# The first attention's weights and tables sent behind X, into the buffers of Y and Z

## The chip, the core and the metric

The kernel runs on one core of one Trainium2 chip. The metric is the device time of one execution in microseconds (us). A core has five engines that run side by side and wait for one another through semaphores: TensorE (PE in the rows; PEld is its weight load), VectorE (DVE), ScalarE (ACT), GpSimd (POOL) and SyncE (SP). A "q" behind an engine's name (SPq) means its instruction queue. Here all bulk transfers are issued by SP.

## What is computed

The program is a chain of four layers on x of shape 16 x 256 x 128, each added to x after a normalisation: an attention with 16 heads of 8 channels, a windowed attention with a GELU layer (twice), a state-space layer, and a SiLU layer. The change touches the first only, cut here to what matters:

```python
def _L0_attn_ref(x, Wq, Wk, Wv, Wo):
    q = (x @ Wq.T).reshape(B, S, H, dk).transpose(0, 2, 1, 3)
    k = (x @ Wk.T).reshape(B, S, H, dk).transpose(0, 2, 1, 3)
    v = (x @ Wv.T).reshape(B, S, H, dk).transpose(0, 2, 1, 3)
    ...
    q = _rope(q, sin, cos)
    k = _rope(k, sin, cos)
    scores = jnp.einsum('bhqd,bhkd->bhqk', q, k) / jnp.sqrt(jnp.float32(dk))
    rel = -jnp.abs(pos[:, None] - pos[None, :])
    scores = scores + slopes[None, :, None, None] * rel[None, None]
    attn = jax.nn.softmax(scores, axis=-1)
    out = jnp.einsum('bhqk,bhkd->bhqd', attn, v)
    return out.transpose(0, 2, 1, 3).reshape(B, S, D) @ Wo.T
```

Here x is the layer's input, already normalised per row.

## The kernel before

**Buffers.** X, Y and Z each hold the whole activation as 32 tiles of 128 rows by 128 channels: X is the running sum, Z the layer's output, Y a copy that the window attention reads. In the first two stages Y is not used at all; Z is first written when the attention's first batch entry is finished (line 519), and Y in the seam behind the attention (lines 283, 299 and 314).

**Stages.** The work is a row of stages, each with its own semaphores; at the end of a stage they are cleared and all engines meet at a barrier. In the first stage (lines 205 to 243) SP sends X in four quarters, each with its own semaphore (line 215), and waits for all four (line 217); VectorE takes statistics of each row of X as the quarters land (line 226), and ScalarE and VectorE turn them into the scale RSTD and offset NMR of each row (lines 182 to 199). POOL builds the identity matrix for the transposes. Then comes the attention, then a seam (normalise Z, add to X, take statistics), and so on.

**The attention** (`attention`, lines 381 to 680) walks over 16 batch entries. For each there is a preparation in eight steps n and eight quads (a quad is four heads on one half of the rows). The queue of each engine is written out by hand: in each of eight steps an engine does a quad of the current entry and one step of the preparation of the next. Four turns are written out as straight code ahead of a loop over pairs of entries (`run`, line 420), so the first entry's preparation is straight code in which `i` is the integer 0; the loop has one pass for two entries.

The preparation of an entry is a chain over the engines: ScalarE makes the normalised tile `a_xn` (line 485, n = 0; for the first entry it waits until POOL has cleared `a_VM`, line 454); TensorE transposes it (608, n = 1); VectorE copies it to `a_xT` (542); TensorE multiplies by the weights for q, k and v in `a_w` (614, 618, 622, n = 2 and 3); VectorE multiplies q and k by the table `a_rope` into `a_rot` (547, twice, n = 2 and 3); POOL adds the halves into `a_qk` (461, twice); ScalarE takes the rounded part `a_qk_high` (497) and VectorE the rest `a_qk_low` (551, n = 5); TensorE spreads both over the array rows with the 0/1 matrices `a_copies` (635, n = 6 and 7). A quad then computes scores (647), adds distances from `a_dist` and finds the least (563), takes the exponential (508), divides on POOL (467), transposes (658) and weighs (670).

**Loads.** When the first stage is over, SP sends nine transfers (lines 444 to 448: six weight matrices into `a_w`, 64 KB each, `a_rope` of 512 KB, `a_dist` of 256 KB, `a_copies_in` of 1024 KB), all on the one semaphore `w_in`, waits for all of them, and then sends the weights of the later stages (`load_weights`, lines 346 to 378). VectorE and TensorE wait for the same semaphore as the first thing in the stage:

```python
@block.vector
def _(e):
    e.wait_ge(S["w_in"], 144)
    e.tensor_copy(copies[:, :, :, :], copies_in[:, :, :, :]).then_inc(S["copies_ready"], 1)
...
@block.tensor
def _(e):
    e.wait_ge(S["w_in"], 144)
    e.wait_ge(S["copies_ready"], 1)
```

The copy on line 536 turns the table into the rounded type that the matmuls of line 635 read. It has 2048 elements in each partition, from SBUF to SBUF.

Of the kernel before, what the change touches and what calls it, by code (L numbers as in the profile page):

```python
# [21 lines left out]
P = 128  # L22
BATCH, SEQ, DIM = 16, 256, 128
TPB = SEQ // P
# [72 lines left out]
def flat(ap):  # L97
    return ap.rearrange("p a c -> p (a c)")


def build(nc, d, out):
    ctx = ExitStack()
    def sb(name, shape, dt=F32):
        return ctx.enter_context(nc.sbuf_tensor(name, shape, dt))
# [8 lines left out]
    @contextmanager  # L113
    def stage():
        stage_semaphores.append([])
        yield
        nc.clear_and_free_semaphores(stage_semaphores.pop())
        nc.all_engine_barrier()

    with ctx:  # L120
        X = sb("X", [P, NT, DIM])
        Z = sb("Z", [P, NT, DIM])
        Y = sb("Y", [P, NT, DIM])
# [12 lines left out]
        def wait_alone(e, semaphore, value):  # L136


            if e.engine not in passed:
                passed[e.engine] = nc.alloc_semaphore(name=f"passed_{len(passed)}")  # L140
            e.wait_ge(semaphore, value)
            e.sem_inc(passed[e.engine], 1)

        def past(e, semaphore, value, alone=False):

            if not (isinstance(value, int) and value <= 0):
                (wait_alone if alone else lambda e, s, v: e.wait_ge(s, v))(e, semaphore, value)
# [54 lines left out]
        GROUP = 4  # L202


        with stage(), nc.Block() as block:
            ident_zero, ident_made, stat_done = sem("ident_zero"), sem("ident_made"), sem("stat_done")
            NLOAD = 4
            x_in = [sem(f"x_in_{c}") for c in range(NLOAD)]
            norm = Norm("x")

            @block.sync
            def _(e):
                for c in range(NLOAD):
                    part = slice(c * NT // NLOAD, (c + 1) * NT // NLOAD)
                    e.dma_start(X[:, part, :], xv[:, part, :]).then_inc(x_in[c], 16)
                for c in range(NLOAD):
                    e.wait_ge(x_in[c], 16)

            @block.vector
            def _(e):  # L220
                for c in range(NLOAD):
                    e.wait_ge(x_in[c], 16)
                    with e.Fori(c * NT // NLOAD // GROUP, (c + 1) * NT // NLOAD // GROUP) as i:
                        for t in range(GROUP):
                            k = bass.ds(i * GROUP + t, 1)
                            e.bn_stats(flat(STAT[:, k, :]), flat(X[:, k, :])).then_inc(stat_done, 1)
                e.wait_ge(stat_done, NT)
                norm.vector(e)

            @block.scalar  # L230
            def _(e):
                e.preload_act_table_set("natural_log_exp_and_others")
                e.wait_ge(ident_made, 1)
                norm.scalar(e)

            @block.gpsimd
            def _(e):
                e.memset(ident[:, :], 0.0).then_inc(ident_zero, 1)
                e.memset(EPS[:, 0:1], LN_EPS)
                e.memset(EPS[:, 1:2], 1e-24)  # L240
                e.wait_ge(ident_zero, 1)
                e.affine_select(out=ident[:, :], in_=ident[:, :], compare_op=ALU.not_equal, fill=1.0,
                                base=0, pattern=[[-1, P]], channel_multiplier=1).then_inc(ident_made, 1)
# [137 lines left out]
        def attention():  # L381
            with ExitStack() as c:
                def tb(name, shape, dt=F32):
                    return c.enter_context(nc.sbuf_tensor(name, shape, dt))
                W = tb("a_w", [P, 6, P])
                rope = tb("a_rope", [P, 4, SEQ])
                dist = tb("a_dist", [P, TPB, SEQ])
                copies_in = tb("a_copies_in", [P, 4, 4, P])
                copies = tb("a_copies", [P, 4, 4, P], F32R)
                xn = tb("a_xn", [P, TPB, P])  # L390
                xT = tb("a_xT", [P, SEQ])
# [8 lines left out]
                MN = tb("a_min", [P, 2, 32])  # L400
                SM = tb("a_sum", [P, 2, 32])
                OT = tb("a_oT", [P, SEQ])
                names = ("w_in copies_ready vm_zero xn_ready xT_psum xT_ready q_psum k_psum v_psum rot_q rot_k qk_ready "
                         "high_ready low_ready vm_ready x_psum x_even x_odd s_psum s_moved p_ready pT_psum pT_even pT_odd pv_done "
                         "ri_ready n_ready oT_ready z_psum z_ready stat_done").split()
                S = {n: sem("a_" + n) for n in names}
# [34 lines left out]
                with nc.Block() as block:  # L441
                    @block.sync
                    def _(e):
                        for n, name in enumerate(["wq", "wqr", "wk", "wkr", "wv", "wo0"]):
                            e.dma_start(W[:, n, :], d[name]).then_inc(S["w_in"], 16)
                        e.dma_start(rope[:, :, :], d["rope"]).then_inc(S["w_in"], 16)
                        e.dma_start(dist[:, :, :], d["dist"]).then_inc(S["w_in"], 16)
                        e.dma_start(copies_in[:, :, :, :], d["copies"]).then_inc(S["w_in"], 16)
                        e.wait_ge(S["w_in"], 144)
                        load_weights(e)  # L450

                    @block.gpsimd
# [79 lines left out]

                    @block.vector
                    def _(e):
                        e.wait_ge(S["w_in"], 144)
                        e.tensor_copy(copies[:, :, :, :], copies_in[:, :, :, :]).then_inc(S["copies_ready"], 1)

                        def prepare(i, u, n):
                            if n == 1:
                                e.wait_ge(S["xT_psum"], i + 1)  # L540
                                past(e, S["v_psum"], i)
                                e.tensor_copy(xT[:, :], ps[:, XBANK, 0:SEQ]).then_inc(S["xT_ready"], 1)
                            for at, x, ready, psum in ((2, 0, "rot_q", "q_psum"), (3, 1, "rot_k", "k_psum")):
                                if n == at:
                                    e.wait_ge(S[psum], i + 1)
                                    past(e, S["qk_ready"], i * 2)
                                    e.tensor_tensor(rot[:, x, :, :].rearrange("p a t -> p (a t)"), ps[:, XBANK + 1 - x, :],
                                                    rope[:, 2 * x:2 * x + 2, :].rearrange("p a t -> p (a t)"), ALU.mult).then_inc(S[ready], 1)
                            if n == 5:
                                e.wait_ge(S["high_ready"], i + 1)  # L550
                                e.tensor_tensor(QKl[:, :, :].rearrange("p a t -> p (a t)"), QK[:, :, :].rearrange("p a t -> p (a t)"),
                                                QKh[:, :, :].bitcast(F32).rearrange("p a t -> p (a t)"), ALU.subtract).then_inc(S["low_ready"], 1)
                            if n in (6, 7):
                                s = 2 * (n - 6)
                                e.wait_ge(S["x_psum"], i * 4 + s + 1)
                                past(e, S["s_psum"], (i - 1) * NQ)
                                e.tensor_copy(QKX[:, u, s, :, :].rearrange("p a t -> p (a t)"), ps[:, XBANK, :]).then_inc(S["x_even"], 1)

                        def move(i, u, q):
                            past(e, S["p_ready"], 4 * (i * NQ + q - 1))  # L560
                            wait_alone(e, S["s_psum"], i * NQ + q + 1)
                            for j, g, r, h in heads(q):
                                e.tensor_tensor_reduce(SBS[:, q % 2, j, :], ps[:, SBANK + j % 2, j // 2 * SEQ:(j // 2 + 1) * SEQ], dist[:, quads[q][1], :],  # L563
                                                       2.0 ** (-8.0 * h / AH), 3.0e38, ALU.add, ALU.min,
                                                       accum_out=MN[:, u, 4 * q + j:4 * q + j + 1]).then_inc(S["s_moved"], 1)
# [31 lines left out]

                    @block.tensor
                    def _(e):
                        e.wait_ge(S["w_in"], 144)  # L600
                        e.wait_ge(S["copies_ready"], 1)

                        def prepare(i, u, n):
                            if n == 1:
                                e.wait_ge(S["xn_ready"], i * TPB + TPB)
                                past(e, S["x_even"], i * 2)
                                for t in range(TPB):
                                    ins = e.transpose(ps[:, XBANK, t * P:(t + 1) * P], xn[:, t, :], ident[:, :])
                                ins.then_inc(S["xT_psum"], 1)
# [1258 lines left out]
```

## Time and profile before

| what | value |
|---|---|
| runs | 1995.26, 1986.44, 1995.75 us; median 1995.26 |
| the profiled execution, its own time | 1994.92 us |
| its span, first to last instruction | 1993.1 us |
| busy: PE / PEld / DVE / ACT / POOL | 1605.1 / 1201.1 / 1572.7 / 1441.4 / 1163.8 us |
| mean granted clock of TensorE | 0.932 of full speed |

The rows come from one execution, recorded by the hardware profiler. Times in the timeline count from the span's start. A row of the timeline has the start, the duration, engine, line of the kernel, operation, and what it writes and reads ("out<-in"), how often (x4), and in brackets how long the engine had been idle and what ended that. Where several instructions are merged into one row, the duration is that of all together. The granted clock (PEclk) is TensorE's, as a share of full speed; it has two levels, and a value between them is a mean over the stretch. "issue" in brackets means that nothing that the profile shows was waited for. An engine that sits idle off the chain that sets the end costs nothing by itself.

### The profile page before, as it was taken

Reading aid. Unit: us, or ns where it says so; the run is one execution under the profiler, and the core shown is the slowest. Engines: PE = TensorE matmul, PEld = TensorE weight load, DVE = VectorE, ACT = ScalarE, POOL = GpSimd, SP = SyncE. Lnnn points to the kernel's source line nnn. Section 1 sums busy time; section 2 is a strip of 40 time slices with the busy share of each in tenths; the row PEclk is TensorE's granted clock in tenths of the full one; section 3 lists DMA queues with packets and bytes.
Section 4 is the critical chain, followed back from the end, with each engine's and each line's share of the span. In section 5 each row is a group of like instructions: output and inputs, shape, how many; then the busy total and the mean of one; then the engine's idle time right before and its main releaser. Section 6 shows DMA issues by size and latency. Waiting matters only on the chain. (4 is left out here: it accounts for less than half of the span.)

```text
span 1993.1 us, 44907 instructions
## 1 busy us (share of the span) xinstructions
PE 1605.1 (81%) x12188; PEld 1201.1 (60%) x12188; DVE 1572.7 (79%) x4356; ACT 1441.4 (72%) x4477; POOL 1163.8 (58%) x1700
## 2 busy tenths in 40 slices
PE   3888888884699999987899999895967777777576
PEld 2666666663366666676466666684645555555365
DVE  4887777787699999844799999666769999999844
ACT  2997888897477777733577777545878788888645
POOL 1665555565567777632577777531048888888501
PEclk8998989997799999989899999997989899999888
DMA  5100000000000000000000000000044444444001
GB/s 164 26 2 2 1 2 1 1 1 2 1 1 0 0 0 0 1 1 1 1 2 0 0 0 0 1 1 0 8 121 132 118 124 126 126 126 127 22 13 42
DMA packets 47606, 64.78 MB, mean 33 GB/s; under 512 B 8948, under 2 KB 21472, under 8 KB 47328
## 3 DMA queue, kind: packets, MB, share of 16 engines
q1 hardware_dynamic: 47456, 63.19, 11.4%
q14 instruction: 106, 0.87, 0.2%
q8 instruction: 44, 0.72, 0.1%
HBM read 60.55 MB, written 2.62 MB: 32 GB/s over the span
## 5 line engine op out<-in xcount | busy, mean ns | idle before, releaser
L785 POOL TENSOR_SCALAR w_probs<-w_probs,w_sum 128x192 f32<-128x192 f32 (+1 forms) x512 | 251.9, 512 | 188.9 <-DVE w_sum L919 187.8
L467 POOL TENSOR_SCALAR a_probs<-a_probs,a_sum 128x256 f32<-128x256 f32 x512 | 242.9, 496 | 173.0 <-DVE a_sum L569 172.9
L1507 POOL TENSOR_TENSOR Y<-m_b_rows,m_du 128x1024 f32<-128x1024 f32 x128 | 300.7, 2365 | 56.0 <-PE ps L1673 39.0
L836 ACT ACTIVATE w_probs<-w_scores,w_min 128x192 f32<-128x192 f32 (+1 forms) x512 | 212.1, 417 | 105.9 <-DVE w_min L913 105.0
L508 ACT ACTIVATE a_probs<-a_scores,a_min 128x256 f32<-128x256 f32 x512 | 253.7, 501 | 22.0 <-DVE a_min L563 22.0
L1551 ACT ACTIVATE ps<-m_dt,m_A 128x255 f32 (+1 forms) x512 | 217.4, 471 | 30.3 <-DVE Y L1599 30.0
L563 DVE CUSTOM_DVE_ANT_0 a_scores<-ps,a_dist 128x256 f32<-128x256 f32 x512 | 186.4, 420 | 61.0 <-PE ps L647 35.2
L775 POOL TENSOR_TENSOR w_rs<-w_qk,w_xpos 128x256 f32<-128x256 f32 x256 | 207.3, 840 | 33.4 <-DVE w_qk L889 30.7
L965 PE MATMUL ps<-w_qkv,w_hT 128*128 128x512 f32 x384 | 199.9, 658 | 5.1 <-DVE w_hT L876 5.1
L1673 PE MATMUL ps<-Y,ident 128*128 128x256 f32 x512 | 138.5, 418 | 54.1 <-DVE Y L1605 54.1
L658 PE MATMUL ps<-ident,a_probs 128*128 128x128 f32 x1024 | 149.9, 286 | 11.3 <-POOL a_probs L467 5.3
L1599 DVE TENSOR_TENSOR_SCAN Y<-ps,Y 128x1024 f32<-128x1024 f32 x64 | 145.8, 2279 | 6.2 <-ACT ps L1551 6.2
L1599 DVE TENSOR_TENSOR_SCAN ps<-ps,Y 128x1024 f32<-128x1024 f32 x64 | 145.9, 2280 | 2.7 <-ACT ps L1551 2.7
L913 DVE CUSTOM_DVE_ANT_0 w_scores<-ps,w_mask 128x192 f32<-128x192 f32 (+1 forms) x512 | 135.0, 319 | 15.5 <-issue 5.7
L1673 PEld LDWEIGHTS ps<-Y,ident 128*128 128x128 f32 x512 | 100.3, 206 | 77.4 <-DVE Y L1605 41.5
L658 PEld LDWEIGHTS ps<-ident,a_probs 128*128 128x128 f32 x1024 | 119.2, 146 | 28.9 <-POOL a_probs L467 8.0
L1565 ACT ACTIVATE m_weighed<-ps,m_c_turned 128x256 f32<-128x256 f32 x256 | 106.7, 467 | 33.0 <-issue 21.9
L965 PEld LDWEIGHTS ps<-w_qkv,w_hT 128*128 128x128 f32 x384 | 72.5, 203 | 83.7 <-issue 74.1
L1653 PE MATMUL ps<-ident,Y 128*128 128x128 f32 x512 | 85.9, 292 | 42.4 <-ACT m_weighed L1565 20.1
L998 PE MATMUL ps<-w_kT,w_qT 64*128 64x192 f32 (+1 forms) x1024 | 106.7, 328 | 16.4 <-ACT w_kT L827 15.2
L1023 PE MATMUL ps<-w_probsT,w_v 128*64 128x128 f32 x1536 | 112.1, 281 | 2.4 <-DVE w_probsT L925 2.4
L1009 PEld LDWEIGHTS ps<-ident,w_probs 128*128 128x128 f32 x768 | 89.7, 142 | 37.1 <-issue 31.0
(204 smaller groups left out, 4116.3 us busy)
## 6 DMA issues: line engine op xcount, KB each, us to landing
m_b_rows<-m_bc_rows SPq DMA_DIRECT2D x128, 256.0 KB, 4.3
m_c_rows<-m_bc_rows SPq DMA_DIRECT2D x64, 256.0 KB, 3.2
X<-in_x SPq DMA_DIRECT2D x4, 512.0 KB, 6.8
out_x<-X SPq DMA_DIRECT2D x8, 256.0 KB, 2.7
w_qkv<-in_wqkv SPq DMA_DIRECT2D x2, 768.0 KB, 4.3
a_copies_in<-in_copies SPq DMA_DIRECT2D x1, 1024.0 KB, 6.2
g_w<-in_w SPq DMA_DIRECT2D x2, 341.0 KB
a_rope<-in_rope SPq DMA_DIRECT2D x1, 512.0 KB, 3.9
```

Source lines behind the costliest of these rows:

```text
L467: e.tensor_scalar(pr, pr, SM[:, u, 4 * q + j:4 * q + j + 1], 1.0, ALU.mult, ALU.mult).then_inc(S["n_ready"], 1)
L508: e.activation(PR[:, q % 4, j, :], SBS[:, q % 2, j, :], ACT.Exp, scale=-1.0, bias=MN[:, u, 4 * q + j:4 * q + j + 1], accum_out=SM[:, u, 4 ...
L563: e.tensor_tensor_reduce(SBS[:, q % 2, j, :], ps[:, SBANK + j % 2, j // 2 * SEQ:(j // 2 + 1) * SEQ], dist[:, quads[q][1], :], 2.0 ** (-8.0 ...
L658: ins = e.transpose(ps[:, TBANK + half, at:at + P], PR[:, q % 4, j, kb * P:(kb + 1) * P], ident[:, :])
L775: e.tensor_tensor(dst[:, :, x, :], src[:, :, 1 - x, :], tab[:, x, :].unsqueeze(1).to_broadcast([P, FH, FD // 2]), ALU.mult)\
L785: e.tensor_scalar(pr, pr, SM[:, m, s, j:j + 1], 1.0, ALU.mult, ALU.mult).then_inc(S["n_ready"], 1)
L836: e.activation(PR[:, t, s, j, to:to + n], SBS[:, s, j, 0:n], ACT.Exp, scale=-1.0, bias=MN[:, m, s, j:j + 1], accum_out=SM[:, m, s, j:j + 1 ...
L965: return e.matmul(ps[:, QBANK + n, :], hT[:, m // 2, at:at + P], wqkv[:, n * INNER:(n + 1) * INNER], start=True, stop=True)
L1507: e.tensor_tensor(HB[:, k % NH, :, :, :], BB[:, k, :, :].unsqueeze(2).to_broadcast([P, PN, CH, SEQ]), DU[:, m, :, :].unsqueeze(1).to_broad ...
L1551: e.activation(decay(k)[:, at + 1:at + SEQ], DT[:, ch, bass.ds(i, 1), 1:SEQ].rearrange("p a s -> p (a s)"), ACT.Exp, scale=A[:, ch, n:n + ...
L1599: e.tensor_tensor_scan(h, decay(k), hb, 0.0, ALU.mult, ALU.add).then_inc(R["h_ready"], 1)
L1673: ins = e.matmul(ps[:, ABANK, ch * SEQ:(ch + 1) * SEQ], ident[:, :], HB[:, k % NH, n, ch, :], start=(k == VECTOR[0] and n == 0 and ch == 0 ...
```

## The change

The nine transfers move from the attention's SP queue into the first stage's, directly behind the four of X. They land in parts of Y (weights, rope table, distances) and of Z (the table of copies), so the four tiles of their own go. One semaphore becomes four, never cleared: `w_in` for the six weights, `rope_in`, `dist_in`, `table_in`. Each is waited for in the straight code of the first entry, where the data are first read: TensorE waits for the weights at n = 2 and for the copied table at n = 6; VectorE waits for the rope table at its first `a_rot`, for the distances at its first quad, and for the table at n = 4, where the copy now stands. SP waits for all four before `load_weights`.

```diff
@@ -202,6 +202,15 @@
         GROUP = 4
 
 
+
+
+        free, free_z = (t[:, :, :].rearrange("p t d -> p (t d)") for t in (Y, Z))
+        W = free[:, 0:6 * P].rearrange("p (a n) -> p a n", a=6)
+        rope = free[:, 6 * P:6 * P + 4 * SEQ].rearrange("p (a s) -> p a s", a=4)
+        dist = free[:, 6 * P + 4 * SEQ:6 * P + 4 * SEQ + TPB * SEQ].rearrange("p (t s) -> p t s", t=TPB)
+        copies_in = free_z[:, 0:16 * P].rearrange("p (a b n) -> p a b n", a=4, b=4)
+        w_in, rope_in, dist_in, table_in = (nc.alloc_semaphore(name="a_" + n) for n in ("w_in", "rope_in", "dist_in", "table_in"))
+
         with stage(), nc.Block() as block:
             ident_zero, ident_made, stat_done = sem("ident_zero"), sem("ident_made"), sem("stat_done")
             NLOAD = 4
@@ -213,6 +222,11 @@
                 for c in range(NLOAD):
                     part = slice(c * NT // NLOAD, (c + 1) * NT // NLOAD)
                     e.dma_start(X[:, part, :], xv[:, part, :]).then_inc(x_in[c], 16)
+                for n, name in enumerate(["wq", "wqr", "wk", "wkr", "wv", "wo0"]):
+                    e.dma_start(W[:, n, :], d[name]).then_inc(w_in, 16)
+                e.dma_start(rope[:, :, :], d["rope"]).then_inc(rope_in, 16)
+                e.dma_start(dist[:, :, :], d["dist"]).then_inc(dist_in, 16)
+                e.dma_start(copies_in[:, :, :, :], d["copies"]).then_inc(table_in, 16)
                 for c in range(NLOAD):
                     e.wait_ge(x_in[c], 16)
 
@@ -382,10 +396,6 @@
             with ExitStack() as c:
                 def tb(name, shape, dt=F32):
                     return c.enter_context(nc.sbuf_tensor(name, shape, dt))
-                W = tb("a_w", [P, 6, P])
-                rope = tb("a_rope", [P, 4, SEQ])
-                dist = tb("a_dist", [P, TPB, SEQ])
-                copies_in = tb("a_copies_in", [P, 4, 4, P])
                 copies = tb("a_copies", [P, 4, 4, P], F32R)
                 xn = tb("a_xn", [P, TPB, P])
                 xT = tb("a_xT", [P, SEQ])
@@ -400,7 +410,7 @@
                 MN = tb("a_min", [P, 2, 32])
                 SM = tb("a_sum", [P, 2, 32])
                 OT = tb("a_oT", [P, SEQ])
-                names = ("w_in copies_ready vm_zero xn_ready xT_psum xT_ready q_psum k_psum v_psum rot_q rot_k qk_ready "
+                names = ("copies_ready vm_zero xn_ready xT_psum xT_ready q_psum k_psum v_psum rot_q rot_k qk_ready "
                          "high_ready low_ready vm_ready x_psum x_even x_odd s_psum s_moved p_ready pT_psum pT_even pT_odd pv_done "
                          "ri_ready n_ready oT_ready z_psum z_ready stat_done").split()
                 S = {n: sem("a_" + n) for n in names}
@@ -441,12 +451,9 @@
                 with nc.Block() as block:
                     @block.sync
                     def _(e):
-                        for n, name in enumerate(["wq", "wqr", "wk", "wkr", "wv", "wo0"]):
-                            e.dma_start(W[:, n, :], d[name]).then_inc(S["w_in"], 16)
-                        e.dma_start(rope[:, :, :], d["rope"]).then_inc(S["w_in"], 16)
-                        e.dma_start(dist[:, :, :], d["dist"]).then_inc(S["w_in"], 16)
-                        e.dma_start(copies_in[:, :, :, :], d["copies"]).then_inc(S["w_in"], 16)
-                        e.wait_ge(S["w_in"], 144)
+                        e.wait_ge(w_in, 96)
+                        for semaphore in (rope_in, dist_in, table_in):
+                            e.wait_ge(semaphore, 16)
                         load_weights(e)
 
                     @block.gpsimd
@@ -532,9 +539,6 @@
 
                     @block.vector
                     def _(e):
-                        e.wait_ge(S["w_in"], 144)
-                        e.tensor_copy(copies[:, :, :, :], copies_in[:, :, :, :]).then_inc(S["copies_ready"], 1)
-
                         def prepare(i, u, n):
                             if n == 1:
                                 e.wait_ge(S["xT_psum"], i + 1)
@@ -542,10 +546,15 @@
                                 e.tensor_copy(xT[:, :], ps[:, XBANK, 0:SEQ]).then_inc(S["xT_ready"], 1)
                             for at, x, ready, psum in ((2, 0, "rot_q", "q_psum"), (3, 1, "rot_k", "k_psum")):
                                 if n == at:
+                                    if isinstance(i, int) and i == 0:
+                                        e.wait_ge(rope_in, 16)
                                     e.wait_ge(S[psum], i + 1)
                                     past(e, S["qk_ready"], i * 2)
                                     e.tensor_tensor(rot[:, x, :, :].rearrange("p a t -> p (a t)"), ps[:, XBANK + 1 - x, :],
                                                     rope[:, 2 * x:2 * x + 2, :].rearrange("p a t -> p (a t)"), ALU.mult).then_inc(S[ready], 1)
+                            if n == 4 and isinstance(i, int) and i == 0:
+                                e.wait_ge(table_in, 16)
+                                e.tensor_copy(copies[:, :, :, :], copies_in[:, :, :, :]).then_inc(S["copies_ready"], 1)
                             if n == 5:
                                 e.wait_ge(S["high_ready"], i + 1)
                                 e.tensor_tensor(QKl[:, :, :].rearrange("p a t -> p (a t)"), QK[:, :, :].rearrange("p a t -> p (a t)"),
@@ -558,6 +567,8 @@
 
                         def move(i, u, q):
                             past(e, S["p_ready"], 4 * (i * NQ + q - 1))
+                            if isinstance(i, int) and i == 0 and q == 0:
+                                e.wait_ge(dist_in, 16)
                             wait_alone(e, S["s_psum"], i * NQ + q + 1)
                             for j, g, r, h in heads(q):
                                 e.tensor_tensor_reduce(SBS[:, q % 2, j, :], ps[:, SBANK + j % 2, j // 2 * SEQ:(j // 2 + 1) * SEQ], dist[:, quads[q][1], :],
@@ -597,10 +608,11 @@
 
                     @block.tensor
                     def _(e):
-                        e.wait_ge(S["w_in"], 144)
-                        e.wait_ge(S["copies_ready"], 1)
-
                         def prepare(i, u, n):
+                            if n == 2 and isinstance(i, int) and i == 0:
+                                e.wait_ge(w_in, 96)
+                            if n == 6 and isinstance(i, int) and i == 0:
+                                e.wait_ge(S["copies_ready"], 1)
                             if n == 1:
                                 e.wait_ge(S["xn_ready"], i * TPB + TPB)
                                 past(e, S["x_even"], i * 2)
```

## Rows read from the trace of the kernel before

**Rows 1.** Who TensorE waited for, 17 to 45 us: total us, times, longest us
```profile
PE ps L608 <- DVE a_copies L536: 29.1, 1, 29.1
```

**Rows 2.** Timeline, 0 to 31 us: start us, duration us, instructions [idle before, releaser]
```profile
0.75 4.13 SPq L215 DMA_DIRECT2D X<-in_x  x4
...
12.60 0.98 DVE L226 BATCH_NORM_STATS2 STAT<-X  x4 [0.20 <-issue]
...
16.61 0.19 DVE L190 SCALAR_TENSOR_TENSOR NMR<-NMR,RSTD 128x32 f32<-128x32 f32 x1 [0.71 <-ACT RSTD L199]
17.76 0.34 SPq L445 DMA_DIRECT2D a_w<-in_wq  x1
17.77 1.80 POOL L454 MEMSET a_VM<- 128x2048 f32 x1 [16.28 <-POOLq L118]
...
19.60 0.88 ACT L485 ACTIVATE a_xn<-X,NMR,RSTD 128x128 f32<-128x128 f32 x2 [3.02 <-POOL a_VM L454]
...
21.47 0.43 SPq L448 DMA_DIRECT2D a_copies_in<-in_copies  x1
...
27.72 1.23 DVE L536 CAST a_copies<-a_copies_in 128x2048 fp32r<-128x2048 f32 x1 [10.92 <-DMA a_copies_in<-in_copies]
...
29.05 0.66 PE L608 MATMUL ps<-ident,a_xn 128*128 128x128 f32 x2 [29.05 <-DVE a_copies L536]
```

**Rows 3.** SP's waits for X, line 217: nanoseconds min/median/max, first and last start us
```profile
L217 SPq EVENT_SEMAPHORE  x2: 17/22/28, 8.7 to 10.3; - x2
```

**Rows 4.** Timeline, 30 to 37 us: the first iteration's preparation, all engines
```profile
30.23 2.08 PE L614 MATMUL ps<-a_xT,a_w 128*128 128x256 f32 x4 [0.52 <-DVE a_xT L542]
...
34.05 0.69 DVE L547 TENSOR_TENSOR a_rot<-ps,a_rope 128x512 f32<-128x512 f32 x1 [1.02 <-PE ps L618]
...
34.82 0.72 POOL L461 TENSOR_TENSOR a_qk<-a_rot 128x256 f32<-128x256 f32 x1 [0.98 <-DVE a_rot L547]
...
36.23 0.69 DVE L551 TENSOR_TENSOR a_qk_low<-a_qk,a_qk_high 128x512 fp32r<-128x512 f32 x1 [1.50 <-ACT a_qk_high L497]
...
36.98 0.39 PE L635 MATMUL ps<-a_qk_high,a_copies 128*128 128x256 f32 x1 [2.22 <-DVE a_qk_low L551]
```

**Rows 5.** Timeline, 415 to 417 us: VectorE, and POOL beside it
```profile
415.55 0.69 DVE L551 TENSOR_TENSOR a_qk_low<-a_qk,a_qk_high 128x512 fp32r<-128x512 f32 x1 [0.58 <-ACT a_qk_high L497]
...
415.65 0.94 POOL L467 TENSOR_SCALAR a_probs<-a_probs,a_sum 128x256 f32<-128x256 f32 x1
...
416.57 0.48 POOL L467 TENSOR_SCALAR a_probs<-a_probs,a_sum 128x256 f32<-128x256 f32 x1
```

**Rows 6.** SP's DMA issues (timeline): first and last of `load_weights`
```profile
27.72 0.33 SPq L348 DMA_DIRECT2D w_qkv<-in_wqkv  x1
...
63.21 0.43 SPq L378 DMA_DIRECT2D m_D<-in_d_skip  x1
```

**Rows 7.** Stretches between starts of the loop's passes, and the fill's: busy us by engine, granted clock
```profile
core 0: us, PE busy (x) PEld busy (x) DVE busy (x) ACT busy (x) POOL busy (x), PEclk, DMA share, GB/s
116.61:170.47 53.86, 45.80 (x538) 34.64 (x536) 42.55 (x179) 46.10 (x165) 33.15 (x68) 1.00 0.01 3
170.47:227.86 57.39, 48.65 (x516) 36.85 (x516) 42.93 (x179) 46.22 (x165) 33.16 (x68) 0.91 0.01 2
227.86:283.80 55.94, 47.53 (x516) 35.92 (x516) 42.49 (x179) 46.22 (x165) 33.15 (x68) 0.94 0.00 1
...
340.81:398.16 57.35, 48.84 (x516) 36.91 (x516) 42.66 (x179) 46.21 (x164) 33.15 (x68) 0.91 0.00 1
...
38.00:51.60 13.60, 10.57 (x40) 7.49 (x39) 8.28 (x39) 10.07 (x36) 4.29 (x10) 0.50 0.42 126
```

**Rows 8.** Timeline: line 614 at two granted clocks, and a pass's start
```profile
46.26 2.08 PE L614 MATMUL ps<-a_xT,a_w 128*128 128x256 f32 x4
...
170.47 0.88 ACT L485 ACTIVATE a_xn<-X,NMR,RSTD 128x128 f32 x2 [3.45 <-issue]
...
403.88 1.13 PE L614 MATMUL ps<-a_xT,a_w 128*128 128x256 f32 x4
```

## Prediction

> **What bounds the kernel now.** I read first TensorE's waits around the start of the first attention [rows 1]. TensorE's longest wait there is 29.1 us, up to its first matmul, and it ends with the copy of `a_copies` on VectorE (line 536); the timeline [rows 2] then shows VectorE idle for 10.92 us ahead of that copy, until a transfer, `a_copies_in`, had landed. Read together they say: one engine waits for a copy, the copy for a DMA, and nothing on TensorE runs before. The same rows show why the DMA is late. SP issues X at 0.75 us, then nothing until 17.76, when the first stage is over; from there nine transfers leave one after the other, the last at 21.47, and the copy starts at 27.72. All other inputs of the first matmul were ready long before: VectorE ends the first stage's statistics at 16.61 + 0.19 = 16.80, POOL clears `a_VM` from 17.77 to 19.57, and ScalarE, which waits for that, has both `a_xn` tiles done at 19.60 + 0.88 = 20.48. So between 20.48 and 29.05 all compute engines but VectorE (1.23 us of copy) stand still. Nothing has been started that could fill this gap later: the whole attention sits behind the first transpose, and the passes of its loop follow one another at 53.9 to 57.4 us each with ScalarE busy for 46 of them [rows 7], so no slack in it would swallow a late start.
>
> **The change, part by part.**
>
> *Transfers moved ahead.* Nine DMA instructions leave SP's queue behind the barrier and enter it behind the four of X. Four X issues end at 0.75 + 4.13 = 4.88; the nine took 17.76 to 21.47 + 0.43 = 21.90, so 4.14 us [rows 2]. SP would be done at about 9.0, then waits for X, whose last quarter lands at 10.3 [rows 3], and reaches the barrier long before VectorE at 16.80: nothing on that path. The data took 27.72 - 17.76 = 9.96 us from first issue to the last landing. Even if all of it runs strictly after X, it has landed by 10.3 + 9.96 = 20.3. The first reader of the weights would be line 614 at 30.23 - 8.5 = 21.7, of the rope table the first `a_rot` behind it, of `copies_in` the moved copy at 34.74 - 8.5 = 26.2 [rows 4]. So I cost all four new waits at nothing; their cover is at least 1.4 us for the weights, which leave first, and more for the others. A wait that is already satisfied is a queue entry of the size of the ones on line 217, 17 to 28 ns [rows 3]; three go to VectorE and two to TensorE where three stood before, so below 0.1 us net, left at zero.
>
> *The wait of TensorE and VectorE removed.* TensorE's first transposes now need only `a_xn`. Before, the matmul started 29.05 - 28.95 = 0.10 us after the copy's end. With 0.07 to 0.10 us behind 20.48 it starts at about 20.55. Gain: 29.05 - 20.55 = **8.5 us**. What is late next is POOL's clearing (1.80 us) and ScalarE's 0.88 us, both in this sum already.
>
> *The copy of the table moved.* It goes on VectorE behind the second `a_rot` and ahead of `a_qk_low` [rows 4]. In the old clock, `a_rot` ends at 34.05 + 0.69 = 34.74 and `a_qk_low` starts at 36.23: VectorE is idle for 1.5 us there and the copy takes 1.23, so on VectorE alone it fits. But in the same gap POOL forms the second half of `a_qk` (34.82 to 35.54), and ScalarE's `a_qk_high`, `a_qk_low` and the first matmul on line 635 (36.98) follow one behind the other. If POOL is held, the chain is. The nearest row is one of POOL against a VectorE operation that reads and writes SBUF alone [rows 5]: `a_qk_low` runs from 415.55 to 416.24, and the POOL instruction that starts at 415.65 takes 0.94 us where its neighbour takes 0.48. It was held 0.46 us, up to 416.11, that is all but the last 0.13 us of VectorE's instruction. The copy would run from 34.73 to 35.96 and by the same measure hold POOL from 34.82 to 35.83: **+1.0 us** on the chain. Bounds: 0 if the copy doesn't hold POOL, 1.23 (its whole length) if it holds it to the end or runs late itself. I take 1.0, since the row shows an instruction with SBUF on both sides, as the copy has. The Trainium skill, SBUF — State Buffer, Who interferes with whom, speaks against this place: a VectorE cast in its two-port mode and a GpSimd instruction exclude each other for the whole instruction, the second to issue waiting; by it the term would be 35.96 - 34.82 = 1.1 and the sum 7.4, by the rows 7.5.
>
> *Later weights.* `load_weights` (lines 346 to 378) follows on SP and starts at about 17.8 in place of 27.72, ending near 53.6 in place of 63.6 [rows 6]. Their first readers are behind the attention. Gain nothing. Relative to the first matmul it starts 1.4 us earlier; the fill runs beside these transfers already [rows 4, 6], and every wait of rows 4 ends with an engine, none with a DMA, so cost nothing.
>
> *Buffers.* Y is first written in the seam behind the attention, Z at the attention's first result, after the copy has been read. Four tiles leave the pool; no instruction changes its size.
>
> *Clock.* The fill runs at a granted 0.50 from 38 to 51.6 us, the lower of the two levels (1.2 GHz) [rows 7]. Before 38 the record says 1.00, but the four matmuls of line 614 took 2.08 us at 30.23 as they did at 46.26 under 0.50, against 1.13 at 403.88 under 1.00 [rows 4, 8]: those too ran at 1.2 GHz. How the fill is clocked when it starts 8.5 us earlier no row can say. The price comes from the passes of the attention loop [rows 7]: the first of the five took 53.86 us at 1.00, the next 57.39 at 0.91, so 2 x 0.09 x 57.39 = 10.3 us at the lower level cost 3.5, and the third 2 x 0.06 x 55.94 = 6.7 us for 2.1: about 0.33 us for each us. Were the fill's 13.6 us at the higher level, that is a gain of up to 4.5 us; the other way little is left to lose, at most the stretch from 36.98 to 38, 0.3 us by that price. I take zero.
>
> **Sum.** -8.5 + 1.0 = -7.5 us. The profiled execution took 1994.92 us (span 1993.1 and 1.8 around it): 1994.92 - 7.5 = 1987.4. The median of the runs shown, 1995.26, lies 0.3 us above the profiled one, so the two bases agree; but one of these runs stands at 1986.44, so single runs move by as much as the gain. Half a per cent, 10.0 us, is about what a measurement of this kernel can tell from no change; -7.5 is 0.38%.
>
> **Rivals.**
>
> *The copy costs nothing and the fill is clocked better.* If POOL is not held, the gain is 8.5 (1986.4); with part of the 4.5 us of the clock it lies between 8.5 and 13.0, 1981.9 to 1986.4, say 1984. For: the copy fits VectorE's gap on paper. Against: the held POOL row, and a fill with few matmuls as before. 0.23.
>
> *X comes later.* The nine transfers start while X is still under way. Did they share its engines evenly from 4.88 on, the last quarter, which had 10.3 - 4.88 = 5.4 us to go, would need 10.8 and land at 15.7, where VectorE wants it at 12.60 [rows 2, 3]: the first stage ends 3.1 us later, gain 4.4, time 1990.5. Against: in the old order the transfer issued last was the one whose landing ended the wait [rows 2], as in one queue served in order. The Trainium skill, DMA: Bandwidth & Descriptors, Queues, rings and completion order, has each ring consumed in order, by which X would not be delayed. 0.08.
>
> *The gain is lost to the clock, and more.* At the loop's head ScalarE stands still for 3.45 us with nothing to wait for [rows 8], and in four of the five passes between heads the clock was low for 7 to 10 us, at 2.1 to 3.5 us each [rows 7]. Where such stretches fall is not bound to the work. A changed start shifts all of it. With two or three more such stretches in this and the later loops the gain is gone: about 1995, 0.05 for between 1993.5 and 2005. To be slower than 2005.2 it needs 17.5 us, that is five more stretches of 3.5 us than before; the attention's loop has room for little more than 3.5 (the pass without one) + 1.4 (the third), so the rest must come from later stages. For: the spread of the runs is 9.3 us. Against: no cause ties the later stages to the start. 0.04, about 2007.
>
> *The change doesn't do what it says.* If one of the four waits is reached before its data, TensorE or VectorE stands there. With the latest landing that the rows allow, 20.3, none does, and the weights leave first of the nine. Were the transfers as late for their readers as before, the whole 8.5 us would be gone: 1994.9. 0.02.
>
> **How the numbers follow.** Forecast as worked out 0.58, better clock 0.23, late X 0.08, gain lost to the clock 0.05, waits met late 0.02, slower 0.04. Predicted 1987.4. The range takes the better fill and some of the runs' own spread below (to 1979.5) and the late X plus 3 us of clock above (to 1993.5). Faster by over 0.5% means below 1985.3: most of the better-clock case (0.16) and the part of the forecast that the runs' spread carries there (0.16): 0.32. Slower 0.04, the rest 0.64.
>
> **What would show it.** Right: TensorE's first matmul at about 20.5 us behind ScalarE's `a_xn`, no wait for a DMA on VectorE behind the first stage; statistics of X still ending at 16.8; the copy of 1.23 us behind the second `a_rot`, with POOL's second `a_qk` ending about 1.0 us later than the free case; the first matmul of line 635 at 36.98 - 7.5 = 29.5; SP's window weights from about 17.8. Wrong: the first matmul waiting for weights, statistics of X with gaps, `a_qk` at its 0.73 us beside the copy, or the attention's end (478 us before) moved by clearly more or less than 7.5 while its start moved by that.

## The result and the profile after

Twenty runs of each kernel: median 1985.90 us changed (1980.80 to 1991.78), 1992.09 before (1986.44 to 1998.33). The ratio is 0.9971, 95% interval 0.9961 to 0.9982: of 1992.09 us that is 5.8 us less, between 3.6 and 7.8. The change makes the kernel faster, clear of the noise, by less than half a per cent. Of all runs compared in this document only two, of the cut kernel e12, count as slow (over 1.5% above its fastest); they are left out of its median. The profiled execution took 1985.83 us (span 1984.1, mean granted clock 0.932).

The timeline of the changed kernel's start, to be laid beside [rows 2, 4, 5]. Line numbers have moved: 620 was 608, 626 was 614, 553 was 547, 557 was 536, 461 was 454, 468 was 461, 647 was 635.

```profile
0.75 4.16 SPq L224 DMA_DIRECT2D X<-in_x  x4
...
4.95 1.74 SPq L226 DMA_DIRECT2D Y<-in_wq  x1
...
10.05 0.43 SPq L229 DMA_DIRECT2D Z<-in_copies  x1
...
13.78 0.98 DVE L240 BATCH_NORM_STATS2 STAT<-X  x4 [0.20 <-issue]
...
17.76 1.80 POOL L461 MEMSET a_VM<- 128x2048 f32 x1 [16.28 <-POOLq L118]
17.88 0.33 SPq L362 DMA_DIRECT2D w_qkv<-in_wqkv  x1
...
20.53 0.69 PE L620 MATMUL ps<-ident,a_xn 128*128 128x128 f32 x2 [20.53 <-ACT a_xn L492]
...
21.83 2.04 PE L626 MATMUL ps<-a_xT,Y 128*128 128x256 f32 x4 [0.61 <-DVE a_xT L546]
...
25.68 0.69 DVE L553 TENSOR_TENSOR a_rot<-ps,Y 128x512 f32<-128x512 f32 x1 [1.01 <-PE ps L630]
...
26.29 1.22 DVE L557 CAST a_copies<-Z 128x2048 fp32r<-128x2048 f32 x1
26.45 1.63 POOL L468 TENSOR_TENSOR a_qk<-a_rot 128x256 f32<-128x256 f32 x1 [0.97 <-DVE a_rot L553]
...
28.78 0.69 DVE L560 TENSOR_TENSOR a_qk_low<-a_qk,a_qk_high 128x512 fp32r<-128x512 f32 x1 [1.27 <-ACT a_qk_high L504]
...
29.57 0.36 PE L647 MATMUL ps<-a_qk_high,a_copies 128*128 128x256 f32 x1 [3.15 <-DVE a_qk_low L560]
```

Read down the starts. The first matmul moved from 29.05 to 20.53 and now waits for ScalarE's `a_xn`. The second `a_rot` moved from 34.05 to 25.68, 8.4 us. Then POOL's `a_qk`, 0.72 us before, takes 1.63 beside the copy, so that the first matmul of the spreading over the rows (line 647) moves from 36.98 to 29.57: 7.4 us. "Spreading" below means this matmul, and "fill" the stretch up to the loop over the entries. From here on the two programs have the same instructions. The windows of the changed kernel, from one start of a loop pass to the next, and in the last row from the last head (the start of the loop's last pass) to ScalarE's table load behind the attention (columns as in [rows 7]):

```profile
163.07:220.10 57.03, 48.67 (x516) 36.84 (x516) 42.66 (x177) 46.18 (x165) 33.04 (x68) 0.91 0.01 1
...
333.13:390.59 57.46, 48.93 (x516) 36.91 (x516) 42.68 (x179) 46.20 (x165) 33.05 (x68) 0.91 0.01 1
390.59:472.03 81.44, 70.03 (x808) 51.45 (x808) 63.17 (x268) 68.64 (x242) 49.56 (x104) 0.96 0.01 1
```

The last head came at 390.59 against 398.16, 7.6 us earlier; the attention's end only 6.0 earlier (478.04 before). Whether that 1.5 us belongs to the change was a question for the experiments.

### The profile page after: what moved, and what is told of

Read it like the earlier page. It is cut to its first block and busy times, and to the rows that moved or that the text cites. A ratio compares the mean times of both kernels' runs of the same rounds, so it can differ in the third digit from the quotient of the medians.

```text
span 1984.1 us, 44911 instructions
## 1 busy us (share of the span) xinstructions
PE 1604.4 (81%) x12188; PEld 1200.5 (61%) x12188; DVE 1573.9 (79%) x4356; ACT 1439.3 (73%) x4477; POOL 1161.7 (59%) x1700
## 5 line engine op out<-in xcount | busy, mean ns | idle before, releaser
L574 DVE CUSTOM_DVE_ANT_0 a_scores<-ps,Y 128x256 f32<-128x256 f32 x512 | 186.4, 420 | 60.8 <-PE ps L659 36.1
L1577 ACT ACTIVATE m_weighed<-ps,m_c_turned 128x256 f32<-128x256 f32 x256 | 106.5, 466 | 29.7 <-issue 18.5
```

## The experiments

My theory was the sum of the prediction: TensorE's start was bound to the copy and the copy to the late table; freed, it gives 8.5 us, of which the copy takes back about 1 by holding POOL. The rivals: the early sending alone is the cause, or the separate waits alone; POOL is held by something else than the copy; the clock gives or takes after the fill.

**The copy moved ahead (e1).** The copy stands ahead of the first `a_rot`:

```diff
+                            if n == 2 and isinstance(i, int) and i == 0:
+                                e.wait_ge(table_in, 16)
+                                e.tensor_copy(copies[:, :, :, :], copies_in[:, :, :, :]).then_inc(S["copies_ready"], 1)
...
-                            if n == 4 and isinstance(i, int) and i == 0:
-                                e.wait_ge(table_in, 16)
-                                e.tensor_copy(copies[:, :, :, :], copies_in[:, :, :, :]).then_inc(S["copies_ready"], 1)
```

> The copy of the table stands ahead of the first a_rot instead of behind the second. If the copy is what held POOL (1.63 us for the second a_qk beside it in the changed kernel, 0.72 before): the copy runs in VectorE's idle 2.3 us between 21.7 and 24.0, the second a_qk takes 0.72 again, the first matmul of the spreading starts 0.9 us earlier, at about 28.65 instead of 29.57, and the whole is 0.9 us below the changed kernel (ratio to before about 0.9966). If POOL was held by something else, such as the transfers of later weights, a_qk stays near 1.6 us and the spreading at 29.6.

The timeline of this kernel:

```profile
21.47 1.22 DVE L549 CAST a_copies<-Z 128x2048 fp32r<-128x2048 f32 x1
...
26.33 0.72 POOL L468 TENSOR_TENSOR a_qk<-a_rot 128x256 f32<-128x256 f32 x1 [0.97 <-DVE a_rot L556]
...
28.54 0.36 PE L647 MATMUL ps<-a_qk_high,a_copies 128*128 128x256 f32 x1 [2.63 <-DVE a_qk_low L560]
```

`a_qk` is back at 0.72 us and the spreading at 28.54, though the weights of the later stages are sent from 17.8 us on as in the changed kernel. So it is the copy that holds POOL, for 0.91 us (1.63 - 0.72). The time, 0.9975 of before (0.9956 to 0.9995), cannot tell one microsecond.

**The copy doubled (e6).** One more copy of the same size, into the unused half of Z, ahead of the real one:

```diff
+                                e.tensor_copy(free_z[:, 16 * P:32 * P], free_z[:, 0:16 * P])
                                 e.tensor_copy(copies[:, :, :, :], copies_in[:, :, :, :]).then_inc(S["copies_ready"], 1)
```

> The copy doubled: one more copy of the table, of the same size, into an unused part of Z ahead of the real one. If VectorE holds POOL instruction by instruction: POOL's second a_qk gets in behind the first copy and again takes 1.6 us, and the second copy is held for POOL's 0.7, so that a_qk_low starts at about 29.4 instead of 28.78. If it holds POOL as long as such instructions follow one another: a_qk about 2.9 us, a_qk_low at 30.0. If the copy doesn't hold POOL at all: a_qk at 0.7 and a_qk_low behind the second copy, at 28.8.

Its timeline:

```profile
26.03 1.22 DVE L557 COPY Z<-Z 128x2048 f32<-128x2048 f32 x1
26.19 1.64 POOL L468 TENSOR_TENSOR a_qk<-a_rot 128x256 f32<-128x256 f32 x1 [0.63 <-DVE a_rot L553]
27.17 1.75 DVE L558 CAST a_copies<-Z 128x2048 fp32r<-128x2048 f32 x1
...
28.84 0.68 DVE L561 TENSOR_TENSOR a_qk_low<-a_qk,a_qk_high 128x512 fp32r<-128x512 f32 x1
```

POOL gets in behind the first copy (1.64 again, not 2.9), and now the second copy is the one that is stretched, from 1.22 to 1.75 us. Here the two engines take turns instruction by instruction. `a_qk_low` now follows the second copy and not POOL's chain; it starts at 28.84, not at the 29.4 expected, as the first copy started 0.26 us earlier than in the changed kernel and the second was held 0.53 us, not 0.7.

**The two halves of the change apart (e2, e3).** e2 keeps the separate waits and sends the nine transfers where they were, into tiles of their own; e3 sends them early and puts all waits in front again, the copy first. For e2, in the attention's SP queue:

```diff
 @block.sync
+    for n, name in enumerate(["wq", "wqr", "wk", "wkr", "wv", "wo0"]):
+        e.dma_start(W[:, n, :], d[name]).then_inc(w_in, 16)
...
```

and for e3, on VectorE (TensorE waits for the same four, and for the copy, ahead of its first transpose):

```diff
 @block.vector
+    e.wait_ge(w_in, 96)
+    for semaphore in (rope_in, dist_in, table_in):
+        e.wait_ge(semaphore, 16)
+    e.tensor_copy(copies[:, :, :, :], copies_in[:, :, :, :]).then_inc(S["copies_ready"], 1)
```

> The four semaphores and the waits at first use, the copy at n = 4, but the nine transfers where they were, in the attention's SP queue, into tiles of their own. If the waits in front were what cost the time: first matmul at 20.5 us; weights landed at 20.05 + 2.2 = 22.3, so the q matmuls 0.5 us later than in the changed kernel; the table landed at 27.7, copy 27.7 to 28.95, POOL not held; spreading at about 29.7 against 29.57, so the same time as the changed kernel within 0.5 us, 7 us below before (ratio about 0.997). If the early sending carries the gain: no more than a us or two below before, spreading near 36.

> The nine transfers behind X, but all waits in front as before, and the copy as VectorE's first instruction. If the late data were the cost, whoever waits for them: the copy at 17.7 us beside POOL's clearing of a_VM; first matmul at 20.5 if the two don't hold one another, up to 21.7 if POOL is held for the copy's 1.2 us; no hold of a_qk later; spreading at 28.5 to 29.7, ratio to before 0.996 to 0.997. If the separate waits at first use carry the gain: first matmul clearly later than 21.7.

The timeline of e2, then that of e3:

```profile
21.88 2.07 PE L621 MATMUL ps<-a_xT,a_w 128*128 128x256 f32 x4 [0.77 <-DMA a_w<-in_wo]
...
29.41 1.23 DVE L552 CAST a_copies<-a_copies_in 128x2048 fp32r<-128x2048 f32 x1 [3.19 <-DMA a_copies_in<-in_copies]
...
31.34 0.55 PE L642 MATMUL ps<-a_qk_high,a_copies 128*128 128x256 f32 x1 [5.47 <-DVE a_qk_low L555]
```

```profile
17.65 1.80 POOL L461 MEMSET a_VM<- 128x2048 f32 x1 [16.16 <-POOLq L118]
...
17.86 2.67 DVE L545 CAST a_copies<-Z 128x2048 fp32r<-128x2048 f32 x1 [1.17 <-PEq L118]
...
20.82 0.66 PE L619 MATMUL ps<-ident,a_xn 128*128 128x128 f32 x2 [20.82 <-DVE a_copies L545]
...
28.75 0.39 PE L646 MATMUL ps<-a_qk_high,a_copies 128*128 128x256 f32 x1 [2.12 <-DVE a_qk_low L560]
```

In e2 the chain runs until the copy, and there meets the table, which landed at 29.4 in this execution: spreading at 31.34, 5.6 us ahead of before and 1.8 behind the changed kernel. My 29.7 had taken the table's landing (27.7) for fixed. In e3 the copy and POOL's clearing overlap from 17.86 on; this time the copy is held, 2.67 us for 1.22, and TensorE starts 0.3 us later than in the changed kernel. Since nothing holds `a_qk` later, the spreading starts at 28.75, 0.8 us **earlier** than in the changed kernel. So early sending alone gives all of the fill's gain and the separate waits add nothing to it here; the waits alone give three quarters of it, by the starts. The times are coarser: e3 0.9979 (0.9960 to 0.9997); e2 0.9990 (0.9972 to 1.0008), where I had expected about 0.997, so the time of the whole kernel does not tell e2 from before.

**The transfers ahead of X (e5).** The nine issues stand in front of the four of X in the first stage's SP queue, everything else as in the changed kernel.

> The nine transfers are issued ahead of X instead of behind. If the queue serves them in order: X lands later by the time of 2.2 MB, some 6 to 10 us, VectorE's first statistics start at 11 to 15 us instead of 5.38 and end that much later, and the first matmul moves to 27 to 30. If all transfers in flight share the engines evenly: X's first quarter would be late by no more than its own time again, about 5 us, and the last by 2 to 6. In the changed kernel the statistics then owe their unchanged times to the order.

Its timeline:

```profile
0.75 0.40 SPq L223 DMA_DIRECT2D Y<-in_wq  x1
...
4.99 8.37 SPq L229 DMA_DIRECT2D X<-in_x  x4
...
13.90 1.01 DVE L240 BATCH_NORM_STATS2 STAT<-X  x4 [13.90 <-DMA X<-in_x]
...
29.05 0.69 PE L620 MATMUL ps<-ident,a_xn 128*128 128x128 f32 x2 [29.05 <-ACT a_xn L492]
```

X's first quarter comes 8.5 us late (13.90 for 5.38), and the first matmul stands at 29.05, by chance just where it stood before the change. Of the 8.5 us, 4.2 are the later issue (4.99 for 0.75); the rest X spends behind the nine, whose last, the table, was issued at 4.51 and landed 7.2 us later, at 11.7, ahead of X's first quarter. The other half of the answer is in the changed kernel. How long the four of X took from issue to landing, in the median, before and changed:

```profile
X<-in_x SPq DMA_DIRECT2D x4, 512.0 KB, 6.8
```

```profile
X<-in_x SPq DMA_DIRECT2D x4, 512.0 KB, 6.8
```

With nine transfers behind them they are no slower: here what is ahead in the queue is served first, and so the late-X rival did not come about. (The statistics alone could not have shown it: VectorE waits for a transfer only ahead of the first and is busy with its own work for the rest, so a last quarter up to 2.3 us late, 10.3 to 12.60 in [rows 2, 3], would not have moved them.) One run took 2001.52 us, beside 1987.69 for one of before.

**A second profile of each kernel (e7, e8).** The kernels are those of before and after, unchanged.

> The kernel before once more, for a second profile. If the part of the attention behind its loop (from the last loop head to the end, 79.88 us in the first profile of before, 81.44 in that of the changed kernel) varies with the clock alone: between 78 and 82 in either kernel, the longer one with the lower clock. If the change makes it longer: again 79.9 here and 81.4 in the changed kernel.

> The changed kernel once more, for a second profile. First matmul at 20.53 and spreading at 29.57 again, since nothing there depends on chance. If the 1.5 us that the attention's last part lost are of the clock: this time somewhere between 78 and 82 us; if they are of the change: 81.4 again.

Windows as above, of before again (e7), then of the changed kernel again (e8):

```profile
171.47:228.83 57.36, 48.73 (x516) 36.98 (x516) 42.67 (x178) 46.18 (x165) 33.03 (x68) 0.91 0.01 1
228.83:283.49 54.66, 45.87 (x516) 35.17 (x516) 42.62 (x178) 46.08 (x165) 33.04 (x68) 0.97 0.00 1
...
392.67:472.61 79.94, 68.44 (x808) 50.84 (x808) 63.39 (x268) 68.54 (x242) 49.56 (x104) 0.98 0.00 1
```

```profile
165.08:222.40 57.32, 48.81 (x516) 36.86 (x516) 42.95 (x181) 46.17 (x164) 33.06 (x68) 0.91 0.01 2
222.40:278.47 56.07, 47.45 (x516) 35.79 (x516) 42.62 (x178) 46.20 (x165) 33.04 (x68) 0.94 0.01 1
...
392.92:474.35 81.43, 70.00 (x808) 51.46 (x808) 63.14 (x266) 68.64 (x242) 49.57 (x104) 0.96 0.00 1
```

The fill of the changed kernel repeats: first matmul at 20.46, spreading at 29.51. Not so what follows: at the loop's second head this execution is 2.0 us behind the other (165.08 against 163.07). In before the fill does not repeat: in e7 the table landed later, the copy started at 28.45 and the spreading at 37.71, so that the changed kernel's lead there is 8.2 us in this pair for 7.4 in the first. In e7 three passes of the loop took 54.6 us at 0.97, where the first two profiles have 56 to 57.5 at 0.91 to 0.94 behind the second head. The same instructions take 1 to 3 us more per pass at the lower clock, and those executions end 10 us apart (1985.53 for before, 1995.08 for the changed kernel): single runs can turn the order round. The last part was 79.9 twice for before and 81.4 twice for the changed kernel, as if it were of the change; the profiles of the cut kernel below bear on that.

**The kernel cut behind the attention (e9 to e12).** To take the later layers' spread away, the window, state-space and SiLU layers are left out; after the attention come its normalisation, the sum and the store, which also waits until the weights of the later layers have landed. The end of `build`, the same in all four (before, after, e4 and e2):

```diff
         with stage():
             attention()
-            seam("n0", Z, into_y=True)
-        for l in range(DEPTH):
...
+            seam("n0", Z, final=True)
```

> The kernel before, cut behind the first attention: after it come its normalisation, the sum and the store, and the window, state-space and SiLU layers are left out. It is the base for the three below, about 500 us. First matmul at 29 to 30 us as in the whole kernel.

> The changed kernel with the same layers left out. If the fill's 7.4 us (spreading at 29.57 instead of 36.98) reach the end of the attention: 7 to 8 us below e9 in the median. If the clock takes part of it back within the attention, as the -5.8 us measured on the whole kernel could mean: 5 to 6 below.

> The separate waits with the transfers where they were (e2), same layers left out. Its spreading started at 31.34, 1.8 us behind the changed kernel and 5.6 ahead of before: 5 to 6 below e9 if the start of the fill sets the end.

| cut kernel | median us (range) | spreading starts |
|---|---|---|
| before (e9) | 497.71 (492.13 to 499.33) | 37.66 |
| changed (e10) | 490.78 (488.77 to 492.34) | 29.14 |
| waits only (e12) | 490.58 (485.70 to 492.79) | 30.19 |
| earliest start (e11) | 490.50 (488.60 to 491.06) | 26.50 |

The lines of the spreading, of before (e9), of the changed kernel (e10) and of waits only (e12):

```profile
37.66 0.45 PE L639 MATMUL ps<-a_qk_high,a_copies 128*128 128x256 f32 x1 [2.53 <-DVE a_qk_low L555]
```

```profile
29.14 0.55 PE L651 MATMUL ps<-a_qk_high,a_copies 128*128 128x256 f32 x1 [3.15 <-DVE a_qk_low L564]
```

```profile
30.19 0.55 PE L646 MATMUL ps<-a_qk_high,a_copies 128*128 128x256 f32 x1 [4.56 <-DVE a_qk_low L559]
```

In these profiles the spreading leads before by 8.5 us in the changed kernel and by 7.5 with waits only, more than in the whole kernel's first profiles (7.4 and 5.6), because the table landed later in e9 (copy at 28.54) and earlier in e12 (28.26). At the last head 7.0 us are left of the changed kernel's 8.5 (391.12 for 398.07). In the times it is 6.9 us below before by the medians, 5.4 by the means (490.7 and 496.1); waits only is 7.1 below, or 5.9 with all six runs (median 491.78). So the order of the gain is that of the fill's, but waits only and the changed kernel are not told apart. The last part of e10, as windows:

```profile
391.12:471.06 79.94, 68.49 (x808) 50.57 (x808) 63.22 (x268) 68.50 (x242) 49.58 (x104) 0.98 0.00 1
```

79.94 us at 0.98 for the changed attention: the 81.4 at 0.96 is one of its values, not a fixed price. The other profiles fit no simple rule. Where the transfers stand in their old place this part took 79.8 to 79.9 us at 0.98 in four profiles (three of before, e2) and 81.43 at 0.96 in one (e12). Where they are sent earlier it took 79.9 in two (e10, e1) and 81.3 to 82.7 at 0.94 to 0.96 in seven, among them e5, whose first matmul came as late as before. The longer value is thus seen more often with the change, without an early start being needed for it; whether the change draws it is open. Four or five runs of each, 2 to 8 us apart within a kernel, do not tell 6.9 from 7.5.

**An earlier start still (e4, e11).** As e1, and ScalarE waits for the clearing of `a_VM` only where it first writes there:

```diff
 @block.scalar
-    e.wait_ge(S["vm_zero"], 1)
...
     if n == 4:
+        if isinstance(i, int) and i == 0:
+            e.wait_ge(S["vm_zero"], 1)
```

> As e1, and ScalarE waits for the clearing of a_VM only where it first writes a_VM (n = 4), not ahead of a_xn. If the chain of the first entry sets the time from the barrier on: a_xn at 17.8 instead of 19.60, first matmul at 18.7, spreading 1.8 us earlier than in e1, at about 26.9; whole 2.7 us below the changed kernel, 9 to 10 below before (ratio about 0.9955). If something else is late by then (weights, copy), spreading stays above 28.

> The version with the copy ahead of the first a_rot and the wait for a_VM at its first write (e4), same layers left out. Its spreading started at 26.75, 2.8 us ahead of the changed kernel: 2.8 below e10 and some 10 below e9 if the start of the fill sets the end; the same as e10 if the clock or a later wait takes it back.

The timeline of e4:

```profile
17.69 0.88 ACT L490 ACTIVATE a_xn<-X,NMR,RSTD 128x128 f32<-128x128 f32 x2 [1.20 <-PEq L118]
...
18.62 0.69 PE L620 MATMUL ps<-ident,a_xn 128*128 128x128 f32 x2 [18.62 <-ACT a_xn L490]
...
26.75 0.36 PE L647 MATMUL ps<-a_qk_high,a_copies 128*128 128x256 f32 x1 [2.57 <-DVE a_qk_low L560]
```

The start moved as expected, 2.8 us ahead of the changed kernel. The time does not show it: 0.9971 (0.9952 to 0.9991) whole, where 0.9955 was expected and lies in the interval, and 490.50 against 490.78 us cut, where 2.8 less was expected. In e11 the last head came at 387.72 against 391.12 in e10, still 3.4 us earlier; its last part then took 81.29 us at 0.96 against 79.94 at 0.98. That profile lost 1.4 us of its lead there, at the lower clock by its rows. Whether an earlier start draws such a stretch more often is open. As it stands, e4 is not shown to be better than the changed kernel.

## Why the prediction was right, and where its sizes were off

The forecast was 1987.4 us and 7.5 us less, by the changed start alone; measured were 1985.90 us and 5.8 less (3.6 to 7.8). That the time came within 1.5 us is in part luck: the base, 1994.92, lies 2.8 us above the median of twenty runs, and this offsets a gain that was taken larger than the one measured. Point by point:

- *Transfers moved ahead, at nothing.* Right in the effect, off in a size: SP was done at 10.48, not 9.0, because the first issue behind X took 1.74 us instead of 0.34. VectorE's statistics kept their times (13.78 as before) and X its 6.8 us to landing, and e5 shows the order that protects them. The Trainium skill, DMA: Bandwidth & Descriptors, Queues, rings and completion order, has each ring consumed in order; the 6.8 us and e5's 8.5 agree.
- *The wait removed, 8.5 us.* First matmul at 20.53 for 20.55 predicted. The four satisfied waits were put at nothing; line 626 started 0.16 us behind `a_xT` (21.25 + 0.42) where it had been 0.06, and is again in e3, which has no wait there; so about 0.1 us of the gain is gone at the second `a_rot` (8.4).
- *The copy's price, 1.0 us.* 0.91, and by the mechanism named: POOL held from 26.45 to all but the last 0.15 us of the copy (0.13 in [rows 5]), free in e1, held in turn in e6. The row it was taken from, [rows 5], was of another kind, a VectorE instruction that reads two tiles where the copy reads one; that the copy holds POOL too was an assumption until e1 and e6. And the price was one of the place only: in e1 and e3 `a_qk` takes its 0.72. By the Trainium skill, SBUF — State Buffer, Who interferes with whom, the lock lasts the whole instruction, by which the estimate was 1.1; the trace agrees in kind (0.91), and in e3 also when POOL's instruction came first and was a clearing that only writes.
- *The start of the spreading.* 29.5 predicted, 29.57 and 29.51 seen.
- *The clock at zero.* This term was put at zero, with up to 4.5 us to gain and 0.3 to lose, and it is the part that the runs do not close. The better-clocked fill did not come as a gain of the change: the 13.6 us from 1.02 us behind the spreading's start, [rows 7]'s stretch, read 0.50, 0.52 and 0.65 in the three profiles of before and 0.64 and 0.50 in the first two of the changed kernel. The same kernel's passes differ by up to 3 us, two profiles of it by 2 us ahead of the second loop head. The gap between 7.4 us at the start and 5.8 measured lies inside the interval; the cut kernel gives 6.9 or 5.4. The prediction's own sign, an attention's end that moves as its start does, is met in part: the end is 6.0 us earlier in the first pair of profiles, 6.8 in the cut pair (471.06 for 477.87), but 1.7 later in e8 than in e7. That some of the gain is systematically given back is neither shown nor excluded.
- *A fixed landing for the table.* I used 27.72 as the old start of the copy. In the other profiles of before it was 28.45 and 28.54, and in e2 29.41: the old kernel's start varied with that transfer by up to 0.8 us, the changed one's does not. So the wait removed was the shortest of three, and the lead at the spreading, 7.4 us as forecast in the first pair, was 8.2 and 8.5 in the others.

## What to carry to other kernels

When a stage begins with a load, ask what is idle ahead of the barrier: a queue that is empty there and a buffer that nobody uses yet took the whole wait off the path here, and then finer waits at first use were worth nothing more (e3). Where such a wait is split, look at what the freed instruction lands beside: a large SBUF-to-SBUF copy on VectorE next to POOL on the critical chain cost 0.9 of 8.4 us, and two steps earlier in the same queue nothing. And read a gain of some microseconds in a kernel of 2000 from the starts in the timeline, in more than one profile of each kernel, and from many runs, since single runs of one kernel lie 10 us apart; five runs of a cut kernel settled little more.

## What the hardware showed that I had not expected

An issue can itself be late: the first DMA behind X took 1.74 us of SP's queue, where the same one took 0.34 in before with nothing ahead of it, and X's four issues took 8.37 us behind the nine in e5, for 4.13 in before. And POOL's clearing, which reads nothing, stretched VectorE's copy from 1.22 to 2.67 us in e3.
